# The first transfers of a streaming matmul: features in four interleaved parts, weights in three transfers

## The edit

The first 8 tiles of features were two transfers of 4 tiles (8 KB in each of 128 rows). Now they are four transfers of 8 tiles (16 KB in a row), each of 32 rows that lie 4 apart; their readers wait for all four. They are issued ahead of the first 8 tiles of weights. The other 32 tiles of weights, one transfer before, are two of 16 tiles, issued behind the features of tiles 8 to 16 and 16 to 24. The buffers of ScalarE's unused output alternate in another phase, since there is one check fewer.

```diff
-FIRST_CUTS = (0, 4, 8, 16, 24, 32, 40)
+FIRST_CUTS = (0, 8, 16, 24, 32, 40)
...
-W_CUTS = (0, 8, 40)
+RISE = 4
+W_CUTS = (0, 8, 24, 40)
...
             for k, (a, b) in enumerate(FIRST):
+                for i in range(RISE if k == 0 else 1):
+                    rows = slice(i, P, RISE) if k == 0 else slice(0, P)
+                    sp.dma_start(x_ring[rows, GC * a:GC * b],
+                                 x_main[0, rows, a:b].rearrange("p t n -> p (t n)")).then_inc(first_landed[k], 16)
                 if k < len(W_FIRST):
                     c, d = W_FIRST[k]
                     sp.dma_start(w_sb[:, c:d], w_main[:, c:d]).then_inc(w_landed[k], 16)
-                sp.dma_start(x_ring[:, GC * a:GC * b],
-                             x_main[0, :, a:b].rearrange("p t n -> p (t n)")).then_inc(first_landed[k], 16)
...
-                act.wait_ge(first_landed[k], 16)
+                act.wait_ge(first_landed[k], 16 * RISE if k == 0 else 16)
...
-                sum_low(k % 2, GC * a, GC * b, low_sums[:, k:k + 1])
+                sum_low((k + len(FIRST)) % 2, GC * a, GC * b, low_sums[:, k:k + 1])
...
-                    dve.wait_ge(first_landed[FIRST_CUTS.index(UT * u)], 16)
+                    dve.wait_ge(first_landed[FIRST_CUTS.index(UT * u)], 16 * RISE if u == 0 else 16)
```

## The program it belongs to

```python
# w_in, b_in: 1024 x 5128 float32, nearly all zeros (ones are rare); W_ft: 5128 x 128
w = w_in @ W_ft + b_ft
b = b_in @ W_ft + b_ft
l0 = us * concatenate([w, b], axis=1) + them * concatenate([b, w], axis=1)
l0 = clip(l0, 0.0, 1.0)
l1 = clip(l0 @ W1 + b1, 0.0, 1.0)      # W1: 256 x 32
l2 = clip(l1 @ W2 + b2, 0.0, 1.0)      # W2: 32 x 32
return l2 @ Wo + bo                    # Wo: 32 x 1
```

## Baseline

| | us |
|---|---|
| median of 3 runs | 118.89 |
| lowest and highest | 118.64, 118.96 |
| the profiled execution's own time | 118.52 |
| its span in the profile | 116.7 |
| PE busy | 94.3 (81%) |
| DVE (VectorE) busy | 79.2 (68%) |
| ACT (ScalarE) busy | 78.4 (67%) |
| DMA: bytes, mean rate over the span | 44.85 MB, 384 GB/s |

### Its profile

One profiled execution on the slowest core, in us unless ns is written; L12 is line 12 of the kernel. 1 busy time (PEld: TensorE's weight loads), 2 busy tenths in 40 slices (PEclk: granted clock), 3 DMA queues, 4 the chain that ended last, 5 costly groups with the idle time before them and its releaser, 6 DMA issues.

```text
span 116.7 us, 1573 instructions
## 1 busy us (share of the span) xinstructions
PE 94.3 (81%) x516; PEld 72.1 (62%) x516; DVE 79.2 (68%) x151; ACT 78.4 (67%) x69; POOL 4.9 (4%) x15
## 2 busy tenths in 40 slices
PE   0049257899888895999989698999999999999951
PEld 0045044676555583767568465676689889899930
DVE  1449282999999997472744797456658955796561
ACT  0333061958759594875959669596998887799900
POOL 1266000000000000000000000000000000000000
PEclk9999955579999999999999999999999999999995
DMA  3999999999999999999999999999999999999100
GB/s 73 430 455 399 444 427 438 432 421 416 438 449 416 421 427 424 427 421 433 433 427 421 427 438 427 427 410 416 424 424 421 413 421 421 414 403 366 41 0 10
DMA packets 5279, 44.85 MB, mean 384 GB/s; under 512 B 612, under 2 KB 1144, under 8 KB 2072
## 3 DMA queue, kind: packets, MB, share of 16 engines
q1 hardware_dynamic: 5048, 44.57, 91.4%
q10 hardware_dynamic: 224, 0.19, 0.5%
HBM read 44.75 MB, written 0.00 MB: 384 GB/s over the span
## 4 chain that ended last, share of the span: by engine, by line
DMA 50%; PE 28%; DVE 13%; issue 5%; SPq 2%; ACT 0%; DVEq 0%; ACTq 0%
DMA x_ring<-x_main 50%; PE ft L284 13%; PE ft L285 12%; DVE x_unit L387 7%; DVE w_low L381 2%; PE bc L295 1%; SPq L196 1%; DVE mixed L413 1%; PE bc L305 1%; DVE w_high L380 1%; SPq L195 1%; PE bc L309 1%; PE bc L312 1%; DVE by_side L406 1%; DVE by_side L377 1%
## 5 line engine op out<-in xcount | busy, mean ns | idle before, releaser
L259 ACT ACTIVATE low_copy<-x_ring 128x2048 uint8<-128x2048 uint16 (+6 forms) x34 | 75.0, 2208 | 29.9 <-DMA x_ring<-x_main 27.0
L284 PE MATMUL ft<-x_unit,w_high 128*128 128x512 f32 (+1 forms) x200 | 71.8, 375 | 11.2 <-DVE x_unit L387 10.9
L285 PE MATMUL ft<-x_unit,w_low 128*128 128x512 f32 (+1 forms) x200 | 68.6, 359 | 0.0
L387 DVE CAST x_unit<-x_ring 128x1024 fp32r<-128x1024 f32 (+3 forms) x85 | 53.9, 681 | 21.1 <-DMA x_ring<-x_main 15.3
L284 PEld LDWEIGHTS ft<-x_unit,w_high 128*128 128x128 f32 x200 | 39.2, 196 | 24.5 <-issue 8.6
L285 PEld LDWEIGHTS ft<-x_unit,w_low 128*128 128x128 f32 x200 | 39.4, 197 | 4.5
L292 PE MATMUL ft<-xr_sb,small_sb 32*128 32x512 f32 (+1 forms) x10 | 2.1, 945 | 7.3 <-DMA xr_sb<-x_rem 7.3
L381 DVE TENSOR_TENSOR w_low<-w_sb,by_side 128x512 fp32r<-128x512 f32 x10 | 6.8, 684 | 0.0
L259 ACT ACTIVATION_READ_ACCUMULATOR low_copy<-x_ring 128x1 f32 (+1 forms) x34 | 6.4, 187 | 0.0
L377 DVE TENSOR_SCALAR by_side<-w_sb 128x512 uint32<-128x512 uint32 x10 | 4.2, 418 | 3.2 <-DMA w_sb<-w_main 3.2
L292 PEld LDWEIGHTS ft<-xr_sb,small_sb 32*128 32x128 f32 x10 | 1.2, 312 | 7.5 <-issue 7.3
(11 more groups left out here) (24 smaller groups left out, 15.9 us busy)
## 6 DMA issues: line engine op xcount, KB each, us to landing
x_ring<-x_main SPq DMA_DIRECT2D x13, 2048.0 KB, 21.1
x_ring<-x_last SPq DMA_DIRECT2D x7, 1024.0 KB, 18.5
x_ring<-x_main SPq DMA_DIRECT2D x4, 1024.0 KB, 16.4
w_sb<-w_main SPq DMA_DIRECT2D x1, 2048.0 KB, 11.0
x_ring<-x_last SPq DMA_DIRECT2D x1, 768.0 KB, 19.9
x_ring<-x_last SPq DMA_DIRECT2D x2, 384.0 KB, 20.4
x_ring<-x_last SPq DMA_DIRECT2D x1, 640.0 KB, 20.1
w_sb<-w_main SPq DMA_DIRECT2D x1, 512.0 KB, 3.9
```

The costliest lines, as they stand in the source:

```text
L259: nc.scalar.activation(low_copy[:, buf, 0:b - a], low, ACT.Copy, accum_out=place).then_inc(checked, 1)
L284: nc.tensor.matmul(bank, w_high[:, w0 + t], x[:, t], start=False, stop=False)
L285: mm = nc.tensor.matmul(bank, w_low[:, w0 + t], x[:, t], start=False, stop=stop and t == tiles - 1)
L387: nc.vector.tensor_copy(x_unit[:, buf, 0:b - a], x_ring[:, a:b]).then_inc(converted, 1)
```

## Measured

The kernel needs nearly the same time, 0.36% more.

The changed kernel took 119.22 us (median of 22 runs, 118.61 to 120.01); the kernel before, run in between, took 118.84 us (22 runs, 118.59 to 119.24). The ratio is 1.0036, with a 95% interval of 1.0024 to 1.0049: slower by about 0.4 us. The profiled execution took 119.16 us, its span is 117.4 us.

What follows compares the result with a forecast made beforehand. The prediction took the kernel to be bound by its stream of transfers. From 118.89 us it took off 0.35 us for a faster opening, with nothing added for compute's later start: about 118.5 us, between 117.9 and 119.4 us.

Steps and rivals of the forecast that it cites:

- the end follows the stream nearly one for one: Whole kernel: its end follows when the stream gets up to rate, its bytes, and the work behind the last piece.
- compute's later start is absorbed: VectorE's first convert moves from 7.75 to near 11.7 us; the queue runs some 21 us ahead, so the end stays.
- 0.7 us of the engines' busy time at the opening: First 4 us: busy 2.2 us, where 0.66 MB at 430 GB/s need 1.5 us; about 0.7 us is not bytes.
- larger rows of features first would win half of it: Opening: 16 KB rows of features replace 4 KB rows of weights; half of the 0.7 us taken as gain, 0.35 us.
- the sum: Whole kernel: 118.89 us less the opening's gain of 0.35 us, about 118.5 us.
- small rows of weights in mid-stream lose what they lost at the opening: Middle of the stream, slower case: small rows of weights lose the same time there; with the 32-row parts, 119.4 us.
- parts with two rows for an engine add half a microsecond: Slower case: the 32-row parts, two rows for an engine, add half a microsecond; with small weights rows, 119.4 us.
- the way named for the other side: Strongest way to be slower: small weights rows mid-stream plus 32-row parts, ending at 119.4 us; chance of slower 0.16.

## Review

### Why the prediction was wrong

The prediction was 118.5 us, 0.35 us faster; the kernel took 119.22 us, 0.38 us slower than the 118.84 us of before.

**Main cause.** The opening of the stream got slower: over its first 10 us the changed kernel moved 306 GB/s, the kernel before 332, and by the mean over the 16 DMA engines tiles 32 to 40 of the first group landed 0.44 us later, a lag that was still 0.46 us at the last landing of the kernel. The greater part of it goes with cutting the first 8 tiles of features into four transfers of 32 rows. With that cut alone, the weights as before, the kernel took 0.40 us more than before; with one transfer of 128 rows in place of the four, and the rest of the change kept, it took 0.20 us more, and the mean lags in their traces were 0.29 and 0.14 us. The cut stretches packets: between 4 and 9 us they took 0.41 us per engine beyond their steady 611 ns for 16 KB, single ones up to 1.5 us, for 0.03 us in the kernel before and in both kernels without parts. The rest goes with the new order and cut of the weights, which alone gave 0.15 us with an interval that reaches zero. The separate times add up to more than the whole, but each is uncertain by some 0.2 us, so they do not settle how it splits.

**That the end follows the stream nearly one for one: right.** In seven kernels that open the stream in other ways, the mean lag of the 16 engines at tile 40 of the first group ran from 0.14 to 5.17 us, and the median time rose by as much within 0.3 us.

**That compute's later start is absorbed: right.** The first convert came at 12.17 us (foreseen: near 11.7), and the ring's first slot was asked for again at 16.09 us, before the 17.22 us of old. With one transfer in place of the four parts the first convert came later still, at 13.62 us, and the kernel took 0.20 us more than before, not 0.38; with the parts alone it came at 10.45 us, and the kernel lost 0.40 us.

**That 0.7 us of the engines' busy time at the opening went into something other than bytes, and that larger rows of features first would win half of it, 0.35 us: the step that failed.** What packets took beyond their steady time ahead of 4 us was 0.54 us per engine with 4 KB rows of weights first, 0.44 us in the change and 0.54 us with one transfer of 16 KB rows. So the first packets were slow with 4 KB and with 16 KB rows, and 0.1 us was won, not 0.35. And the sum had no term for what the parts cost behind 4 us, where packets were stretched by 0.41 us.

**That small rows of weights in mid-stream lose what they lost at the opening, and parts with two rows for an engine add half a microsecond: the way named for the other side, and right in its second half.** Behind the features a 4 KB packet of weights took 172 ns on average, 159 steady, so small rows lose little there. The parts of 32 rows do lose, 0.40 us when put in alone. The prediction named this cost at nearly its size, and left it out of its sum.

**What stretches the packets is shown in part.** With parts of 32 adjacent rows, the same number and size, the opening ran at 200 to 261 GB/s from 4 to 10 us and the kernel took 4.89 us more than before; with four parts of all 128 rows, 4 KB in a row, the stretch fell to 0.08 us. So which rows a part takes matters, not that there are four parts. It is not enough to be free of the stretch, though: the kernel with four parts of all 128 rows still took 0.34 us more than before. The Trainium skill, in "DMA: Bandwidth & Descriptors", section "The descriptor swizzle", says that in a transfer of 128 partitions each engine writes one SBUF port of its own. That in a part of 32 rows 4 apart, two for an engine, engines meet at ports for a time is argued from that and from the adjacent rows; no run shows which engine wrote where, and none tells the partitions written from the rows of memory read.

### What to carry to other kernels

Where a stream of transfers bounds a kernel and its queue runs far ahead, look at what a change at the opening does to the bytes moved by its end: compare the landing of a transfer behind it in both traces, by the mean over the 16 engines. Here that told the medians better than the last engine did, which fell back once more late in the changed kernel's trace. Behind the first 4 us, transfers that cover all 128 partitions kept their packets near steady length here; cutting one by rows stretched them, and the kernel lost 0.4 us with rows 4 apart and 4.9 us with adjacent rows. A busy share above what the bytes need tells that packets are slow, not that larger rows will make them faster.

### What the runs showed of the hardware

Parts of 32 adjacent rows ran at about half the rate: 200 to 261 GB/s from 4 to 10 us with the engines busy all the time, and 1.24 us for a packet of 16 KB that takes 0.61 us in the steady stream. Holding ScalarE's three small transfers back until the first 8 tiles of features had landed, at 9.73 us, made the opening worse, 320 to 381 GB/s from 2 to 10 us, and cost 1.0 us beyond the change; this is not explained.

In each of these traces packets of 16 KB in an "instruction" queue run among the features. The DMA view of the kernel before, 40 to 48 us, with packets, MB and share of 16 engines:

```profile
q1 hardware_dynamic: 221, 3.36, 99.3%
q8 instruction: 1, 0.02, 0.9%
q14 instruction: 1, 0.01, 0.3%
```

0.9% of 16 engines over 8 us is 1.1 us of one engine. About there the spread between the first and the last engine of a landing rises from 0.83 to 1.68 us in the kernel before, from 1.05 to 1.68 in the changed one, and it doesn't fall again. In the changed kernel another such packet, of 1.09 us, starts at 91.8 us, and the spread rises from 1.72 to 2.15 us there; in the kernel before one starts at 91.3 us, and the spread stays near 1.7 us. That the packets do this is an inference from the time at which they run.
